# Second layer norm and first expert units by token halves, with new banks, buffers and an early exp table

**Profile.** The page is one execution under the profiler, slowest core; times in us unless marked ns, Lnnn a source line. Parts: engine busy times, 40 slices in busy tenths (PEclk is TensorE's granted clock), DMA queues, the critical chain, the costliest instruction groups (busy, mean ns, idle before and its releaser), DMA issues. The chain is left out here.

```text
span 1509.3 us, 23404 instructions
## 1 busy us (share of the span) xinstructions
PE 1478.6 (98%) x7158; PEld 681.6 (45%) x7158; DVE 865.5 (57%) x1824; ACT 578.1 (38%) x1111; POOL 136.9 (9%) x284
## 2 busy tenths in 40 slices
PE   9999999999999999999999999999999999999899
PEld 4434444444444344444444444444444444455443
DVE  2487777777643555554554445666665545566743
ACT  1845554444322444443322223444443221167331
POOL 0111111111000000000000000000000002072300
PEclk9999999999999999999999999999999999999999
DMA  8266666655435233332112322333332122000000
GB/s 322 75 188 184 188 183 179 156 149 149 129 91 113 84 102 107 98 98 61 49 49 75 86 84 84 104 103 99 99 89 77 49 77 85 28 1 10 13 1 28
DMA packets 147394, 148.76 MB, mean 99 GB/s; under 512 B 84426, under 2 KB 84682, under 8 KB 147348
## 3 DMA queue, kind: packets, MB, share of 16 engines
q1 hardware_dynamic: 147076, 147.13, 34.0%
q0 software_dynamic: 272, 1.05, 0.2%
HBM read 106.16 MB, written 25.21 MB: 87 GB/s over the span
## 5 line engine op out<-in xcount | busy, mean ns | idle before, releaser
L1471 PE MATMUL banks<-qu,pt 128*128 128x512 f16 x2304 | 530.7, 380 | 5.5 <-DVE qu L1119 3.4
L1471 PE MATMUL banks<-ah,pn 128*128 128x512 f16 x2304 | 528.8, 379 | 2.4 <-DVE ah L1148 2.3
L1471 PEld LDWEIGHTS banks<-qu,pt 128*128 128x128 f16 x2304 | 225.0, 98 | 280.9 <-DVE ea L1128 5.4
L1471 PEld LDWEIGHTS banks<-ah,pn 128*128 (+1 forms) x2304 | 223.2, 98 | 280.2 <-issue 14.9
L757 ACT ACTIVATE ea<-banks,st 128x512 f32<-128x512 f32 x192 | 149.2, 777 | 507.8 <-DVE st L1138 507.8
L1148 DVE SCALAR_TENSOR_TENSOR ah<-ea,st,ah 128x512 f16<-128x512 f32 x192 | 144.4, 752 | 151.7 <-ACT ah L762 151.7
L1136 DVE TENSOR_REDUCE st<-banks 128x1 f32<-128x512 f32 x192 | 132.6, 691 | 110.4 <-PE banks L1471 110.4
L1471 PE MATMUL banks<-pn 128*128 128x512 f16 (+5 forms) x672 | 182.7, 426 | 4.1 <-DVE pn L1367 1.8
L762 ACT ACTIVATE ah<-ea,st 128x512 f16<-128x512 f32 x192 | 138.6, 722 | 81.8 <-DVE st L1146 81.8
L1151 DVE SCALAR_TENSOR_TENSOR acc<-ea,st,acc 128x512 f32<-128x512 f32 x192 | 143.3, 746 | 0.0
L1471 PE MATMUL banks<-hs,wr 128*128 128x512 f16 x576 | 129.2, 379 | 0.2
(11 more groups left out here) (237 smaller groups left out, 1010.6 us busy)
## 6 DMA issues: line engine op xcount, KB each, us to landing
pt<-pt_scratch SPq DMA_DIRECT2D x128, 256.0 KB, 2.7
wr<-weight_units SPq DMA_DIRECT2D x84, 256.0 KB, 2.7
cx<-in_ctx SPq DMA_DIRECT2D x64, 256.0 KB, 3.0
pt_scratch<-pt SPq DMA_DIRECT2D x64, 256.0 KB, 3.0
weight_units<-wr SPq DMA_DIRECT2D x28, 256.0 KB, 3.0
cx<-in_wqkv_t SPq DMA_DIRECT2D x24, 256.0 KB, 2.8
cx<-in_w_t SPq DMA_DIRECT2D x24, 256.0 KB, 2.7
cx<-in_w SPq DMA_DIRECT2D x24, 256.0 KB, 2.7
```

The lines of the kernel that those rows point to most:

```text
L1471: return pe.matmul(o, w, r, start=start, stop=stop, **kw)
```

**Timings so far.**

| | before |
|---|---|
| median of three runs | 1510.07 us (1509.29 to 1511.21) |
| the profiled execution's own time | 1511.1 us |
| its span | 1509.3 us |
| TensorE busy, granted clock | 98% of the span, 0.998 |
| VectorE, ScalarE, GpSimd busy | 57%, 38%, 9% |
| slot attention and q, k, v products | to 1359 us of the span |
| 16 heads | 1358 to 1415 us |
| ScalarE's load of the exp table | 1362.09 to 1363.37 us; TensorE's first product for it was done by 1362.65 us |
| output product | 1416.95 to 1427.6 us |
| layer norm, first hidden unit begins | 1425.58 us, 1438.62 us |
| expert units | 1438.62 to 1504.0 us |
| last addition and store | 1504.0 to 1509.3 us |

**Reference program.**

```python
x = x + slot_attention(layernorm(x), ctx)        # 3 iterations with a GRU cell, over 8192 rows
x = x + attention(layernorm(x))                  # 16 heads of 32, causal, over 512 tokens
x = x + experts(layernorm(x))                    # 6 experts of 256, top 2 of 6

# attention
attn = softmax(where(causal, q @ k.T * scale, -inf))
out = (attn @ v).reshape(B, T, C) @ w_out.T

# experts
q = tanh((x @ proj_w.T) / 0.3)                   # router
topk_w = softmax(top_k(-((6 - q @ anchors.T) / 2) / temp, 2))
h = gelu(einsum('btd,edh->bteh', x, w1))         # 12 units of 128 hidden columns
out = einsum('bteh,ehd,bte->btd', h, w2, expert_weights)
```

**Change tried.** Five things are changed. The exp table is loaded by a tiny activation ahead of the heads. The five far pairs get five buffers instead of three, and their copies wait for no other pair. Token tile 3 of the output product goes to bank 2 instead of bank 3 (bank 3 also holds the even pairs' sums), and TensorE starts that product when the last exponentials are set instead of when pair 6 is divided. VectorE's layer norm is reordered so that tiles 0 and 1 are normed and split before tile 3 is added. TensorE does the hidden products of units 0 to 3 in two halves of 256 tokens, the first halves of all four before the second ones, with the transposes and the router between them; unit 4 and what follows come one unit sooner in its order.

```diff
--- before.py
+++ after.py
@@ -180,6 +180,7 @@
         h32_flat = h32[:, :, :].rearrange("p c k -> p (c k)")
         ea_flat = ea[:, :, :].rearrange("p a k -> p (a k)")
         pair32 = [hs_flat.bitcast(F32)[:, n * K:(n + 1) * K] for n in range(3)]
+        pair32 += [b[:, PCOLS:PCOLS + K] for b in (h32_flat, qu_flat.bitcast(F32))]
         inv_wide = hs_flat.bitcast(F32)[:, 3 * K:4 * K]
         v32 = region(0, TT * D).rearrange("p (t d) -> p t d", t=TT)
         e32 = (region(TAIL_W + 2 * TT * D, PCOLS), qu_flat.bitcast(F32)[:, 0:PCOLS], h32_flat[:, 0:PCOLS],
@@ -302,8 +303,8 @@
             return (ps[6], ps[4], ps[5], ps[7]) if a % 2 == 0 else ps[0:4]
 
         H_BANK = [(ps[4], ps[5], ps[1], ps[2])[q] if q < 4 else ps[4 + q % 2] for q in range(12)]
-        O_BANK = (ps[4], ps[5], ps[6], ps[3])
-        T_BANK = (ps[4:8], (ps[0], ps[1], ps[2], ps[7]))
+        O_BANK = (ps[4], ps[5], ps[6], ps[2])
+        T_BANK = (ps[4:8], (ps[0], ps[1], ps[3], ps[7]))
         GELU = (ea[:, 0], ea[:, 1], qu_flat.bitcast(F32)[:, 0:K], qu_flat.bitcast(F32)[:, K:2 * K])
         S_BANK = ps[4:7]
         ST_BANK = ps[0:3]
@@ -481,7 +482,7 @@
                 n, first = pair % 2, 64 - 64 * (pair % 2)
                 sp.wait_ge(pair_kept, pair + 1)
                 for k in range(2):
-                    sp.dma_start(sum_dram[pair, k:k + 1], pair32[pair % 3][first + HD * k:first + HD * k + 1, :]).then_inc(sums_out[n], 16)
+                    sp.dma_start(sum_dram[pair, k:k + 1], pair32[pair][first + HD * k:first + HD * k + 1, :]).then_inc(sums_out[n], 16)
                 sp.wait_ge(sums_out[n], 32 * (pair // 2 + 1))
                 if pair >= 2:
                     sp.wait_ge(sums_inverted, pair - 1)
@@ -648,7 +649,7 @@
                 if pair >= 3:
                     pool.wait_ge(att_high, 1)
                     pool.wait_ge(att_low, 1)
-                pool.tensor_tensor(att32[pair // 2 % 2][rows], pair32[pair % 3][rows], inv_wide[rows], ALU.mult).then_inc(far_set, 1)
+                pool.tensor_tensor(att32[pair // 2 % 2][rows], pair32[pair][rows], inv_wide[rows], ALU.mult).then_inc(far_set, 1)
 
             def att_rest(g):
                 pool.wait_ge(att_high, g + 1)
@@ -910,6 +911,7 @@
                     act.wait_ge(att_set, 2 * (g + 1) - FAR_PAIRS)
                 act.activation(att_t[:, g, :, 0], att32[g % 2].rearrange("p (i t) -> p i t", i=TT), ACT.Copy).then_inc(att_high, 1)
 
+            act.activation(st[:, 46:47], ones[:, 0:1], ACT.Exp)
             keep_m(0)
             for h in range(H):
                 exps(h, 0)
@@ -925,11 +927,11 @@
                 act.wait_ge(xh_low, TT + i + 1)
                 act.activation(xnT[:, :, i * P:(i + 1) * P], T_BANK[1][i].rearrange("p (c t) -> p c t", c=C), ACT.Copy).then_inc(x32_set, 1)
 
-            for i in range(TT):
+            for i in (0, 2):
                 high_x(1, i)
-                if i >= 1:
-                    keep_xn(i - 1)
-            keep_xn(TT - 1)
+                high_x(1, i + 1)
+                keep_xn(i)
+                keep_xn(i + 1)
             act.wait_ge(z_mm, TT)
             act.activation(rope_t[:, 0, 0:TT * NE], ps[6][:, 0:TT * NE], ACT.Tanh, scale=1 / QUANT_TEMP).then_inc(router_exps, 1)
 
@@ -984,23 +986,14 @@
                     dve.tensor_scalar(dst[:, i], src[:, i], st[:, 120 + 2 * i:121 + 2 * i], st[:, 12 + i:13 + i],
                                       ALU.subtract, ALU.mult).then_inc(done, 1)
 
-            def layer_norm_by_tile(src, dst, powers, done, tile_stats, follow):
-                def norm(i):
-                    dve.wait_ge(pool_pow, powers + i + 1)
-                    dve.tensor_scalar(dst[:, i], src[:, i], st[:, 120 + 2 * i:121 + 2 * i], st[:, 12 + i:13 + i],
-                                      ALU.subtract, ALU.mult).then_inc(done, 1)
-
-                for i in range(TT):
-                    tile_stats(i)
-                    dve.tensor_scalar(st[:, 8 + i:9 + i], st[:, 121 + 2 * i:122 + 2 * i], LN_EPS, None, ALU.add)\
-                        .then_inc(ln_stats, 1)
-                    if i >= 1:
-                        norm(i - 1)
-                    if i >= 2:
-                        follow(i - 2)
-                norm(TT - 1)
-                follow(TT - 2)
-                follow(TT - 1)
+            def tile_eps(i):
+                dve.tensor_scalar(st[:, 8 + i:9 + i], st[:, 121 + 2 * i:122 + 2 * i], LN_EPS, None, ALU.add)\
+                    .then_inc(ln_stats, 1)
+
+            def tile_norm(src, dst, powers, done, i):
+                dve.wait_ge(pool_pow, powers + i + 1)
+                dve.tensor_scalar(dst[:, i], src[:, i], st[:, 120 + 2 * i:121 + 2 * i], st[:, 12 + i:13 + i],
+                                  ALU.subtract, ALU.mult).then_inc(done, 1)
 
             dve.wait_ge(x_in, 16)
             layer_norm(x_s, x_s, x_normed)
@@ -1280,7 +1273,16 @@
                 split_low(xh[n][:, 1, :, i * P:(i + 1) * P], T_BANK[n][i].rearrange("p (c t) -> p c t", c=C), S_X,
                           xh[n][:, 0, :, i * P:(i + 1) * P], xh_low)
 
-            layer_norm_by_tile(x1, xn, 4, xn_set, slot_tile_stats, lambda i: low_x(0, i))
+            for i in range(TT):
+                slot_tile_stats(i)
+                tile_eps(i)
+                if i >= 1:
+                    tile_norm(x1, xn, 4, xn_set, i - 1)
+                if i >= 2:
+                    low_x(0, i - 2)
+            tile_norm(x1, xn, 4, xn_set, TT - 1)
+            low_x(0, TT - 2)
+            low_x(0, TT - 1)
 
             def rotate(n):
                 i, w = n % TT, n // TT
@@ -1341,10 +1343,7 @@
 
             def keep_pair(pair):
                 dve.wait_ge(pv_mm, pair + 1)
-                if pair >= 3:
-                    dve.wait_ge(far_set, pair - 2)
-                    dve.wait_ge(sums_out[(pair - 3) % 2], 32 * ((pair - 3) // 2 + 1))
-                dve.tensor_copy(pair32[pair % 3], PV_BANK[pair % 2][:, :]).then_inc(pair_kept, 1)
+                dve.tensor_copy(pair32[pair], PV_BANK[pair % 2][:, :]).then_inc(pair_kept, 1)
 
             def far_invert(pair):
                 dve.wait_ge(sums_in[pair % 2], 16 * (pair // 2 + 1))
@@ -1390,15 +1389,34 @@
                 divide(pair)
             att_rest(HG - 1)
 
-            def attention_tile_stats(i):
+            def add_attention(i):
                 dve.wait_ge(o_mm, i + 1)
                 step(dve.scalar_tensor_tensor(x1[:, i], O_BANK[i][:, :], aw[:, 70:71], x1[:, i], ALU.mult, ALU.add))
+
+            def attention_tile_stats(i):
                 step(dve.bn_stats(st[:, 96 + 6 * i:102 + 6 * i], x1[:, i]))
                 step(dve.bn_aggr(st[:, 120 + 2 * i:122 + 2 * i], st[:, 96 + 6 * i:102 + 6 * i]))
 
 
 
-            layer_norm_by_tile(x1, xn, 8, xn_set, attention_tile_stats, lambda i: low_x(1, i))
+            for i in range(2):
+                add_attention(i)
+                attention_tile_stats(i)
+                tile_eps(i)
+            tile_norm(x1, xn, 8, xn_set, 0)
+            add_attention(2)
+            tile_norm(x1, xn, 8, xn_set, 1)
+            attention_tile_stats(2)
+            tile_eps(2)
+            low_x(1, 0)
+            low_x(1, 1)
+            add_attention(3)
+            attention_tile_stats(3)
+            tile_eps(3)
+            tile_norm(x1, xn, 8, xn_set, 2)
+            tile_norm(x1, xn, 8, xn_set, 3)
+            low_x(1, 2)
+            low_x(1, 3)
             step(dve.reduce_sum(st[0:W3, 32:32 + NE], ident[0:W3, 0:W3].rearrange("p (k e) -> p e k", e=NE), AX.X))
             dve.tensor_copy(pick, st[0:W3, 32:32 + NE].unsqueeze(2).to_broadcast([W3, NE, P])).then_inc(pickers_set, 1)
 
@@ -1802,7 +1820,7 @@
                     pv(h // 2 - 1, h % 2)
             pv(H // 2 - 1, 0)
             pv(H // 2 - 1, 1)
-            pe.wait_ge(att_set, H // 2 - 1 - FAR_PAIRS)
+            pe.wait_ge(e_set, 2 * H)
             for g in range(HG):
                 attention_out(g)
             def router(i):
@@ -1811,20 +1829,21 @@
                     ins = mm(ps[6][:, i * NE:(i + 1) * NE], xnT[:, c, i * P:(i + 1) * P], pj[:, c * NE:(c + 1) * NE], c == 0, c == C - 1)
                 ins.then_inc(z_mm, 1)
 
-            for i in range(TT):
-                busy((3, 5, 5, 2)[i], ps[7])
-                turn_xn(1, i)
-                if i >= 2:
-                    router(i - 2)
-
-            def hidden(q):
+            busy(6, ps[7])
+            turn_xn(1, 0)
+            busy(3, ps[7])
+            turn_xn(1, 1)
+            busy(7, ps[7])
+
+            def hidden(q, first=0, last=K):
                 if q >= 4:
                     pe.wait_ge(h_act, (q - 3) if q < 6 else q - 1)
                 for c in range(C):
                     for pi, (a, b) in enumerate(PARTS3):
-                        ins = mm(H_BANK[q][:, :], tail_w[:, W1 + 4 * (q // 4) + c, a, (q % 4) * P:(q % 4 + 1) * P], xh[1][:, b, c, :],
-                                 c == 0 and pi == 0, c == C - 1 and pi == 2)
```

(31 more changed lines are left out.)

**After the run.** Faster: a run takes 0.53% less time than it did.

The changed kernel takes 1502.2 us (median of five runs, 1500.83 to 1504.02); the kernel before took 1509.32 us in the same session (1509.2 to 1511.21). The ratio is 0.9947, 95% interval [0.9935, 0.9958]: 0.5% faster, 7.1 us by the medians. The profiled execution of the changed kernel took 1500.83 us and has a span of 1499.0 us.

A forecast was written before the change was run, and what follows sets the result against it. TensorE was taken to bound the kernel only from the first hidden unit on, with waits deciding before that. Gains of 0.7 + 2.5 + 1.7 + 2.0 = 6.9 us, less some for new small waits, gave 1503.5 us, range 1501.2 to 1506.3.

The forecast's parts named there:

- four gains: The predicted savings from exp table, five buffers, output product start and layer norm order: 0.7 + 2.5 + 1.7 + 2.0 = 6.9 us.
- new small waits: An allowance, not sized separately, taken off the 6.9 us sum to reach 1503.5 us.
- The exp table: Ahead of the heads: the 1.28 us load moves into ScalarE's wait, so the first exponential starts about 0.7 us sooner.
- Five buffers: In the heads: VectorE's waits to copy pairs 3 and 4 go, two excesses of about 1.25 us, 2.5 us.
- The output product's bank: At the output product's start: it no longer waits until 1416.95 for pair 6's division through bank 3, gaining about 1.7 us.
- the last group's input would be early enough: In the output product: its last group's input, ready about 1422.5, would still be early enough for the 1.7 us gain.
- The norm by halves: At the layer norm: tiles 0 and 1 split about 7.9 us after the first addition, not 13.0; 2 us remain.
- the router's chain of small VectorE steps: Behind the hidden work's start: this 5.6 us chain is just covered by four half products.
- The danger named: Around the layer norm: TensorE's clock falls from 2.4 to 1.2 GHz, costing 12 us, giving 1515 us; slower 0.03.

**Why the prediction was right.**

The prediction was 1503.5 us, 6.6 us less than the kernel before, with a range of 1501.2 to 1506.3 us; measured are 1502.2 us and 7.1 us less. Of the 1.3 us between the two times, 0.75 us is the kernel before itself, which took 1509.32 us beside the result and 1510.07 us ahead of it. The forecast summed four gains to 6.9 us and took some off for new small waits; the four stages gave 7.57 us.

The main cause is that four waits in a row lay on the path of the end and each was shortened, and that behind them TensorE has no slack to give anything back. By stage, from the profiles before and after: 2.53 us in the layer norm and the start of the experts, 2.49 us in the heads, 1.84 us at the start of the output product, 0.71 us at the exp table, 7.57 us together. With one part undone at a time, exactly one stage went back to its old length and the other three stayed within 0.15 us. So the four gains add up: undone singly they are 2.54, 2.54, 1.85 and 0.71 us.

**The exp table (forecast 0.7 us, measured 0.71 us).** The load of 1.28 us stood between ScalarE's first copy and the first exponential; TensorE's product was ready 0.7 us before the load ended. With the load put back there, that stretch was 1.91 us again instead of 1.20 us, and the heads behind it kept their 45.20 us. The Trainium skill, page ScalarE: Activation LUTs, section What ACT_TABLE_LOAD costs, gives about 1283 ns for the load and about 1380 ns for a drain with it. The trace agrees with the load, 1.28 us. It shows no such drain: from the start of the load to the first exponential it is 1.30 us, and the measurement decides.

**Five buffers (forecast 2.5 us, measured 2.49 us).** VectorE's copies of pairs 3 and 4 each stood 2.5 us because GpSimd's division had to free a buffer first, and the maxima of a head to come (12 and 14) stood behind the copy. The step that was right was to price the wait by the distance between heads (4.35 us against 3.06 us, so about 1.25 us each) and not by the idle time. The forecast read the 4.35 us between heads 11 and 12 beside the wait for pair 4, though they come from the wait for pair 3; pair 4's excess lies between heads 13 and 14, 4.28 us apart. As it counted one excess for each pair, its sum is right (1.29 + 1.22 = 2.51 us). The pricing held: with three buffers again VectorE was idle 4.98 us ahead of the two copies, and the heads took 2.54 us more.

**The output product's bank (forecast 1.7 us, measured 1.84 us).** Bank 3 holds pair 6's sums until they are divided, and TensorE waited for that division after pair 7's product was done. With bank 2 it goes on without a gap for 10.92 us, pair 7's product included. TensorE's wait was 1.80 us; the forecast put the end of pair 7's product 0.05 us late and rounded down. With bank 3 and the wait put back, the stage was 14.51 us instead of 12.66 us. That the last group's input would be early enough was right, but only just: it was ready 3.13 us ahead of the first addition before the change and 1.0 us (1416.85 against 1417.85) after it. With three buffers put back the product's 48 matmuls took 10.70 us instead of 10.56 us. A still earlier start should gain next to nothing here, but no run shows it.

**The norm by halves (forecast 2.0 us, measured 2.53 us).** This term was mis-sized. Hidden work starts 7.63 us after the first addition, not 7.9 us, and 13.04 us before; and the stretch from that start to the last additions grew from 65.39 us to 68.27 us, by 2.88 us and not 3.2 us. Two transposes (1.26 us) and two router products (1.85 us) did move behind the start; the half products cost nearly nothing extra (2.79 us for two, 2.76 us for a whole), and the router's chain of small VectorE steps was covered nearly as forecast: TensorE stood 0.38 us for it, 0.43 us before. The forecast did not ask how much halving brings without the new order. With token halves on TensorE but the old order on VectorE, the stage was 77.91 us, against 75.90 us with both and 78.43 us with neither: 0.5 us from the halves, and 2.0 us more once VectorE splits tiles 0 and 1 first. The new order without halves was not run. By the changed kernel's trace it would bring about 0.1 us, an estimate: a whole product needs the last split too, which still ends 12.9 us after the first addition. The 2.0 us belong to the two together.

**The danger named** was a lower granted clock in the thinner stretch around the norm. In the profile of the changed kernel the clock is 1.00 from the first addition to the last ones. Single runs with a mean clock of 0.998 took 1503.6 and 1504.0 us instead of 1500.8 to 1501.0 us, but they have no trace, so where their clock fell stays open.

**The span of the profile moved more than the time.** It is 10.3 us shorter, 2.7 us more than the four stages give. Most of this is not the change's: the instant before the heads varied over the eight profiles from 1358.8 to 1361.5 us, and in the kernel before 2.0 us of it are two dips of the clock, told below. The other 0.7 us are there by 76 us of the span and stay unexplained. A reading of the two spans alone would have credited the change with 10 us; the medians (7.1 us) and the stages (7.57 us) agree with each other.

**What to carry to other kernels.**

Price a wait on a side engine by how much later the next round starts, not by the idle time: 5.0 us of idle VectorE were worth 2.5 us. And pair each wait with the round that it holds up, which can be the one after next. Where a matmul stage waits for a normalisation, split the products and reorder the vector engine together: splitting them in halves brought 0.5 us, and finishing the first half's norm ahead of the last tile's addition brought 2.0 us more, which whole products, by the estimate above, could hardly have used. When a saving is a few microseconds in 1500, cut both traces at the same instants and undo one part at a time; the stages that were left alone repeated to 0.15 us or better where the times of single runs spread by 3 us.

**What the runs showed of the hardware that was not expected.**

The granted clock of TensorE can fall in one execution of a kernel and not in another, at the same place. After the slot attention TensorE waits 2.39 us for VectorE and then does four transposes and eight dummy matmuls. Timeline of before, then of after:

```profile
1311.16 1.06 PE L1474 MATMUL banks<-sm,h 128*128 128x128 f32 x4 [2.39 <-DVE h L1263]
...
1312.02 3.21 PE L1471 MATMUL banks<-pn,hf 128*128 128x512 f16 x8
```

```profile
1309.44 0.66 PE L1492 MATMUL banks<-sm,h 128*128 128x128 f32 x4 [2.39 <-DVE h L1256]
...
1309.94 1.89 PE L1489 MATMUL banks<-pn,hf 128*128 128x512 f16 x8
```

The same eight matmuls took 3.21 us in one and 1.89 us in the other. The window of before shows why (stretch, length, busy times, granted clock third from the end):

```profile
1312.00:1316.00 4.00, 4.00 (x17) 1.89 (x15) 3.22 (x13) 0.30 (x1) 2.11 (x3) 0.66 0.00 0
```

The mean of 0.66 is a mixture of 1.2 and 2.4 GHz. In all seven other profiles the series took 1.89 us after the same wait. The dip cost 0.97 us up to the heads (60.64 us from the last gate product's start at 1300.84 to the first copy, against 59.67 us from 1299.12).

A second dip lies between 908 and 914 us in the profile of before, and one like it between 494 and 500 us in the profile with the old norm and whole products. Both windows, that of before first:

```profile
908.00:914.00 6.00, 5.61 (x20) 2.11 (x20) 3.05 (x6) 1.75 (x4) 0.00 (x0) 0.72 0.10 16
```

```profile
494.00:500.00 6.00, 5.61 (x19) 1.90 (x18) 3.54 (x7) 2.20 (x5) 0.19 (x1) 0.72 0.06 4
```

Each follows a wait of TensorE for VectorE of 1.69 us, which is as long in the profiles without the dip. Each cost 1.0 us: from the same product near 76 us to the last gate product it is 1224.37 us and 1224.30 us in these two profiles, and 1223.24 to 1223.33 us in the six others. So the old norm's profile reaches the heads latest of all variants, at 1360.69 us, for no cause in its edit.

The last 0.68 us of the 2.69 us were there before 76.5 us (75.79 us after, 76.47 us before, for the same product on TensorE) and go with neither dip; over the eight profiles that product starts between 75.79 and 76.76 us, and what makes the difference is open.
